# A linear-attention block between two sign-weight feed-forward layers: the output bias moved from TensorE to GpSimd, and the last LayerNorm moved from VectorE to ScalarE

## The chip, the cores and the metric

The kernel runs on the 8 NeuronCores of one Trainium2 chip, all with the same program and each on its own eighth of the batch: 4 sequences of 2048 tokens per core, 1024 features. A core has TensorE (matmul, with a separate row in the profile for its weight loads), VectorE (DVE in the profile), ScalarE (ACT), GpSimd (POOL), SyncE (SP, which here only issues transfers) and 16 DMA engines. The metric is the device time in microseconds of the slowest core; lower is better. The three runs of the kernel before took 1602.91, 1605.65 and 1706.86 us, median 1605.65 us.

## The reference, cut to what matters

```python
x = x + 0.5 * ffn(layernorm(x), weight)        # ffn: einsum with sign(weight)
x = x + attn(layernorm(x), Wq, bq, Wk, bk, Wv, bv, Wo, bo)
x = x + 0.5 * ffn(layernorm(x), weight)

def attn(x):                                    # 16 heads of 64
    Q, K, V = x @ Wq.T + bq, x @ Wk.T + bk, x @ Wv.T + bv
    Q, K = elu(Q) + 1, elu(K) + 1
    KV, Z = sum_n K[n,d] V[n,e], sum_n K[n,d]   # per sequence and head
    out = (Q @ KV) / (Q . Z + 1e-6)
    return out @ Wo.T + bo
```

LayerNorm has no gain and no offset: `(x - mean) / sqrt(var + 1e-5)`. In this text y1, y2 and y3 are the three values of `x` on the left, and u0, u1 and u2 the three normalised inputs in bf16. The change touches `+ bo` and the LayerNorm that makes u2 from y2.

## The kernel before, in words

A core's 8192 tokens are 64 tiles of 128 tokens (`NT = 64`). Tokens lie on the partitions; a tile is 128 x 1024. Five instruction streams, one for each engine, are written out by hand in the order in which they run. Nothing plans them: each `wait_ge` names a semaphore and a count, and an engine stands at a wait until it is met, with all that it has behind it.

**First phase** (a loop over `SLOTS`). For each tile: load x, LayerNorm, first feed-forward (16 matmuls into `pF`), y1 written to DRAM (`y1scr`, one 512 KB transfer from GpSimd's queue), LayerNorm, the Q, K and V projections (48 matmuls), phi(Q) written to DRAM (`qscr`), and K'V summed over a sequence. The activations are turned feature-major by transposing transfers from SP's queue.

**Second phase** (a loop over `t`, lines 171 to 188 on SP, 228 to 250 on GpSimd, 331 to 362 on VectorE, 416 to 421 on ScalarE, 497 to 524 on TensorE). It is a pipeline over tiles. In iteration t:

- TensorE does the numerator and denominator of tile t (lines 504 and 507, 8 + 8 small matmuls), then the output projection of tile t-2 (line 425 by way of 516: two halves of 512 columns, 8 matmuls each, and after each half one matmul of a single row, line 428, `ones_row` times `bor`, which adds bo to the sum in `pF`), then the second feed-forward of tile t-4 (16 matmuls, also line 425). Before these it waits for VectorE's attn of tile t-1, the transposed attn (`dAT`) and VectorE's y2 of tile t-3, and the transposed u2 (`dU2T`) and VectorE's y3 of tile t-5.
- VectorE does y3 of tile t-5 (line 337, reads `pO` and y2), u2 of tile t-3 (line 344, y2 minus mean times rstd, to bf16), the reciprocal of the denominator and attn of tile t (lines 348, 349, 352), y2 of tile t-2 (line 359, `pF` plus the reloaded y1 in `xt`), and that tile's mean and variance (lines 260, 261, 362, `mv2`, semaphore `vMv3`).
- ScalarE does only rstd of y2: Ln, then Exp (lines 368 and 370), semaphore `sR3`.
- SP issues the store of y3 (t-5), the transpose of u2 (t-3) and the transpose of attn (t), in that order, each after a wait for VectorE.
- GpSimd issues the reloads of y1 into `xt` (six buffers, `NX`; four tiles ahead, each after VectorE's y2 has freed its buffer, line 233), and every fourth tile the 1 MB reload of phi(Q).

The buffers around the change: `pF` and `pO` one each in PSUM, `xt` six, `y2` four, `u2` two, `u2fm` three, `attnfm` four. At the start GpSimd also loads the biases; `bk` is broadcast to all 128 partitions (512 KB), `bo` goes to one partition as bf16 (`bor`). VectorE, ScalarE and TensorE wait for all five bias transfers (`gBias`) before their first tile.

Of the kernel before, what the change touches and what calls it, by code (L numbers as in the profile page):

```python
# [7 lines left out]
F32 = mybir.dt.float32  # L8
# [7 lines left out]
D = 1024  # L16
P = 128
# [13 lines left out]
def build_nc():  # L31
# [20 lines left out]
    with es:  # L52
# [8 lines left out]
        bvb = sb("bvb", [P, 8, HD], F32)  # L61
        bor = sb("bor", [1, D], BF16)
        ones_row = sb("ones_row", [1, P], BF16)
# [25 lines left out]
        rs1 = sb("rs1", [P, 2, 1], F32)  # L89
        rs2 = sb("rs2", [P, 2, 1], F32)  # L90
        ddb = sb("ddb", [P, NH], F32)
        rdb = sb("rdb", [P, NH], F32)
# [37 lines left out]
        vQ, vKb, vPhiK, vKvz = sem("vQ"), sem("vKb"), sem("vPhiK"), sem("vKvz")  # L130
        vAttn, vY2, vMv3, vU2, vY3 = sem("vAttn"), sem("vY2"), sem("vMv3"), sem("vU2"), sem("vY3")
        sC, sR1, sR2, sR3, sEQ, sEK, sV = sem("sC"), sem("sR1"), sem("sR2"), sem("sR3"), sem("sEQ"), sem("sEK"), sem("sV")
        tF, tQ, tK, tV, tKV = sem("tF"), sem("tQ"), sem("tK"), sem("tV"), sem("tKV")
# [7 lines left out]
        def _(e):  # L141
# [29 lines left out]
            for t in range(NT + 6):  # L171
                o = t - 5
                if 0 <= o < NT:
                    e.wait_ge(vY3, o + 1)
                    e.dma_start(out=tok(out, o), in_=y3[:, o % 2, :]).then_inc(dOut[o % 2], 16)
                h = t - 3
                if 0 <= h < NT:
                    e.wait_ge(vU2, h + 1)
                    if h >= 3:
                        e.wait_ge(tF2, h - 2)  # L180
                    e.dma_start(out=u2fm[:, h % 3, :, :], in_=u2[:, h % 2, :],
                                transpose=True).then_inc(dU2T[h % 3], 16)
                if t < NT:
                    e.wait_ge(vAttn, t + 1)
                    if t >= 4:
                        e.wait_ge(tWo, t - 3)
                    e.dma_start(out=attnfm[:, t % 4, :, :], in_=attn[:, t % 2, :],
                                transpose=True).then_inc(dAT[t % 4], 16)
# [4 lines left out]
        def _(e):  # L193
# [13 lines left out]
                        in_=bvh[1:2, :].broadcast_to([64, D // 2])).then_inc(gBias, 16)  # L207
            e.dma_start(out=bor[:, :], in_=bo[:, :]).then_inc(gBias, 16)
            e.wait_ge(sSw, 6)
# [32 lines left out]
            for g in range(min(2, NG)):  # L242
                load_q(g)
            for t in range(min(NX - 2, NT)):
                load_y1(t)
            for t in range(NT):
                if t % 4 == 3 and t // 4 + 2 < NG:
                    load_q(t // 4 + 2)
                if t + NX - 2 < NT:
                    load_y1(t + NX - 2)  # L250

        vn = [0]
# [11 lines left out]
        def _(v):  # L264
# [66 lines left out]
            for t in range(NT + 6):  # L331
                o = t - 5
                if 0 <= o < NT:
                    v.wait_ge(tF2, o + 1)
                    if o >= 2:
                        v.wait_ge(dOut[o % 2], 16 * (o // 2))
                    v.scalar_tensor_tensor(y3[:, o % 2, :], pO, 0.5, y2[:, o % 4, :],  # L337
                                           ALU.mult, ALU.add).then_inc(vY3, 1)
                h = t - 3
                if 0 <= h < NT:  # L340
                    v.wait_ge(sR3, h + 1)
                    if h >= 2:
                        v.wait_ge(dU2T[(h - 2) % 3], 16 * ((h - 2) // 3 + 1))
                    v.tensor_scalar(u2[:, h % 2, :], y2[:, h % 4, :], mv2[:, h % 2, 0:1], rs2[:, h % 2, :],
                                    ALU.subtract, ALU.mult).then_inc(vU2, 1)
                if t < NT:
# [9 lines left out]
                if 0 <= w < NT:  # L356
                    v.wait_ge(tWo, w + 1)
                    v.wait_ge(dY1i[w % NX], 16 * (w // NX + 1))
                    v.tensor_tensor(y2[:, w % 4, :], pF[:, :], xt[:, w % NX, :], ALU.add).then_inc(vY2, 1)  # L359
                    v.wait_ge(vY2, w + 1)  # L360
                    bn_two(v, st2, y2[:, w % 4, :])
                    v.bn_aggr(mv2[:, w % 2, :], st2[:, :, :].rearrange("p a b -> p (a b)")).then_inc(vMv3, 1)  # L362
# [10 lines left out]
        def _(e):  # L373
# [42 lines left out]
            e.wait_ge(vU1, NT)  # L416
            for t in range(NT):
                e.wait_ge(vMv3, t + 1)
                if t >= 2:
                    e.wait_ge(vU2, t - 1)  # L420
                rstd(e, mv2[:, t % 2, 1:2], ln2[:, t % 2, :], rs2[:, t % 2, :], sR3)

        def proj_half(e, dst, lhs, w_sb, h, bias_row=None):
            for c in range(8):
                mm = e.matmul(dst, lhs(c), w_sb[:, c, h * 512:(h + 1) * 512], start=(c == 0),  # L425
                              stop=(bias_row is None and c == 7))
            if bias_row is not None:
                mm = e.matmul(dst, ones_row[0:1, :], bias_row[0:1, h * 512:(h + 1) * 512], start=False, stop=True)  # L428
            return mm

        @block.tensor
        def _(e):
# [64 lines left out]
            for t in range(NT + 4):  # L497
# [13 lines left out]
                if 0 <= w < NT:  # L511
# [3 lines left out]
                    for h in range(2):  # L515
                        mm = proj_half(e, pF[:, h * 512:(h + 1) * 512], lambda c: attnfm[:, w % 4, c, :], wo, h,
                                       bias_row=bor)
                    mm.then_inc(tWo, 1)
# [36 lines left out]
```

## Time and profile before

| | |
|---|---|
| runs, us | 1602.91, 1605.65, 1706.86; median 1605.65 |
| profiled execution, us | 1604.52, span 1603.0 on its slowest core (core 6) |
| spans of the other cores, us | 1586.4 to 1601.8 |
| TensorE busy | 1462.9 us, 91% of the span |
| VectorE busy | 1066.6 us, 67% |
| ScalarE busy | 333.1 us, 21% |
| GpSimd busy | 122.4 us, 8% |
| first phase, core 6 | to about 1030 us |
| second phase, core 6 | about 1030 to 1603 us |

The busy shares are averages over two phases with different work. A share of the DMA engines can pass 1, since it is the sum of the times of the packets, and packets overlap. The granted clock is that of TensorE, 1.00 being 2.4 GHz and 0.50 being 1.2 GHz.

### The profile page before, as it was taken

The numbers are of one execution on the slowest core, as the hardware profiler recorded it, in microseconds if no ns is written. First come the engines' busy times: TensorE is split into PE (matmuls) and PEld (weight loads), VectorE is DVE, ScalarE is ACT, GpSimd is POOL, SyncE is SP. The second block draws the span as 40 slices with busy tenths as digits, with TensorE's granted clock in tenths as the row PEclk, the third lists the DMA queues.
The fourth block names the chain that finished last, engine by engine and source line by source line (L and its number), as shares of the span: only waits on it lengthen the run. The fifth ranks groups of instructions, "written<-read, shape, count | busy, mean of one in ns | idle before, by whom it ended". The sixth has DMA issues, their size and how long they took to land.

```text
span 1603.0 us, 24761 instructions; the slowest of 8 cores (1586.4 to 1603.0 us)
## 1 busy us (share of the span) xinstructions
PE 1462.9 (91%) x8193; PEld 665.3 (42%) x8352; DVE 1066.6 (67%) x1746; ACT 333.1 (21%) x713; POOL 122.4 (8%) x229
## 2 busy tenths in 40 slices
PE   0477999999999999999999998689999999998998
PEld 0133444444444444444444444334444444443443
DVE  1275676777677677767776763467777777775775
ACT  2022333323333323333223323100000000000000
POOL 2010000000000000000000000100000000000000
PEclk9798999999999999999999999899999999999999
DMA  9977554455555645554445430578988888999863
GB/s 232 203 165 159 126 132 121 131 119 119 141 129 128 129 121 130 128 130 129 128 120 131 106 93 26 147 173 205 224 226 222 215 201 232 215 210 197 214 167 112
DMA packets 320365, 249.90 MB, mean 156 GB/s; under 512 B 276016, under 2 KB 276016, under 8 KB 318192
## 3 DMA queue, kind: packets, MB, share of 16 engines
q1 hardware_dynamic: 289920, 138.45, 41.7%
q0 software_dynamic: 30320, 109.86, 23.3%
q8 instruction: 69, 1.13, 0.3%
q14 instruction: 56, 0.46, 0.1%
HBM read 105.65 MB, written 83.89 MB: 118 GB/s over the span
## 4 chain that ended last, share of the span: by engine, by line
PE 86%; DMA 8%; DVE 4%; issue 2%; ACT 0%; SPq 0%; DVEq 0%; ACTq 0%
PE pR L425 40%; PE pF L425 27%; PE pR L475 13%; DMA u0fm<-u 3%; PE pF L428 2%; DMA attnfm<-attn 2%; PE pR L504 2%; PE pK L458 1%; DMA u2fm<-u 1%; DVE kvz L300 1%; DMA wo<-wfT 1%; PE pK L507 1%; DVE y L287 0%; DMA xt<-x 0%; DVE st L260 0%
## 5 line engine op out<-in xcount | busy, mean ns | idle before, releaser
L425 PE MATMUL pF<-sw,u0fm 128*128 128x512 bf16 x993 | 241.1, 393 | 81.9 <-DMA u0fm<-u 78.7
L425 PE MATMUL pF<-wo,attnfm 128*128 128x512 bf16 x1021 | 245.6, 383 | 13.3 <-DMA attnfm<-attn 11.9
L425 PE MATMUL pR<-wv,u1fm 128*128 128x512 bf16 x1023 | 231.2, 379 | 6.9 <-DVE phiQ L313 6.9
L425 PE MATMUL pR<-sw,u2fm 128*128 128x512 bf16 x963 | 228.8, 380 | 8.8 <-DVE y L337 3.1
L425 PE MATMUL pR<-wk,u1fm 128*128 128x512 bf16 x997 | 230.0, 379 | 1.5
L475 PE MATMUL pR<-u1fm,wq 128*128 128x512 bf16 x988 | 224.5, 379 | 7.4 <-issue 6.2
L368 ACT ACTIVATE ln<-mv,epsc 128x1 f32<-128x1 f32 x192 | 56.5, 294 | 674.1 <-DVE mv L362 527.0
L425 PEld LDWEIGHTS pF<-sw,u0fm 128*128 128x128 bf16 x1024 | 102.3, 100 | 210.9 <-issue 98.4
L287 DVE SCALAR_TENSOR_TENSOR y<-pF,xt 128x1024 f32<-128x1024 f32 x64 | 78.3, 1224 | 125.4 <-PE pF L425 125.4
L425 PEld LDWEIGHTS pR<-wv,u1fm 128*128 128x128 bf16 x1024 | 100.0, 98 | 128.4 <-issue 8.3
L425 PEld LDWEIGHTS pR<-wk,u1fm 128*128 128x128 bf16 x1024 | 100.2, 98 | 120.8
L425 PEld LDWEIGHTS pR<-sw,u2fm 128*128 128x128 bf16 x1024 | 95.0, 98 | 126.4 <-issue 20.7
L475 PEld LDWEIGHTS pR<-u1fm,wq 128*128 128x128 bf16 x1024 | 95.2, 98 | 111.3 <-issue 3.3
L425 PEld LDWEIGHTS pF<-wo,attnfm 128*128 128x128 bf16 x1024 | 90.8, 98 | 121.9 <-issue 32.2
L394 ACT ACTIVATE eq<-pR,bqs 128x512 bf16<-128x512 f32 x128 | 88.0, 687 | 249.5 <-PE pR L475 246.2
L359 DVE TENSOR_TENSOR y<-pF,xt 128x1024 f32<-128x1024 f32 x64 | 78.4, 1225 | 77.7 <-PE pF L428 77.7
L404 ACT ACTIVATE ek<-kb,neg 128x1024 bf16<-128x1024 bf16 x64 | 73.5, 1148 | 239.8 <-DVE kb L324 239.8
L337 DVE SCALAR_TENSOR_TENSOR y<-pR,y 128x1024 f32<-128x1024 f32 x64 | 78.4, 1225 | 48.1 <-PE pR L425 48.1
L313 DVE SCALAR_TENSOR_TENSOR phiQ<-pR,bq,eq 128x512 bf16<-128x512 f32 x128 | 96.1, 751 | 13.3
L260 DVE BATCH_NORM_STATS2 st<-y 128x6 f32<-128x512 f32 x128 | 88.9, 695 | 13.2
L324 DVE TENSOR_TENSOR kb<-pR,bk 128x512 bf16<-128x512 f32 x128 | 87.3, 687 | 12.1 <-PE pR L425 4.9
L352 DVE TENSOR_TENSOR attn<-pR,rdb 128x1024 bf16<-128x1024 f32 x64 | 78.4, 1225 | 18.5 <-DVE rdb L349 10.8
(60 smaller groups left out, 1003.0 us busy)
## 6 DMA issues: line engine op xcount, KB each, us to landing
xt<-x SPq DMA_DIRECT2D x64, 512.0 KB, 4.8
y1scr<-y POOLq DMA_DIRECT2D x64, 512.0 KB, 2.9
xt<-y1scr POOLq DMA_DIRECT2D x64, 512.0 KB, 5.2
out<-y SPq DMA_DIRECT2D x64, 512.0 KB, 4.0
qscr<-phiQ POOLq DMA_DIRECT2D x64, 256.0 KB, 3.6
phiQ<-qscr POOLq DMA_DIRECT2D x16, 1024.0 KB, 8.3
wo<-wfT SPq DMA_DIRECT2D x8, 512.0 KB, 9.1
wq<-wqT POOLq DMA_DIRECT2D x1, 2048.0 KB, 19.1
```

Of the source, the lines that this page charges most:

```text
L260: v.bn_stats(st[:, 0, :], src[:, 0:512])
L287: v.scalar_tensor_tensor(y1[:, f % 3, :], pF[:, :], 0.5, xt[:, f % NX, :], ALU.mult, ALU.add).then_inc(vY1, 1)
L313: v.scalar_tensor_tensor(phiQ[:, g % 2, c, :], pR[:, (6 * i + k) % 4, :], bq1[:, c:c + 1], eq[:, n % 2, :], ALU.add, ALU.max).then_inc(vQ, 1)
L324: v.tensor_tensor(kb[:, i % 2, h * 512:(h + 1) * 512], pR[:, (6 * i + 2 + h) % 4, :], bk1[:, h * 512:(h + 1) * 512], ALU.add).then_inc(vKb, 1)
L337: v.scalar_tensor_tensor(y3[:, o % 2, :], pO, 0.5, y2[:, o % 4, :], ALU.mult, ALU.add).then_inc(vY3, 1)
L352: v.tensor_tensor(attn[:, t % 2, :].rearrange("p (g e) -> p g e", e=HD), pN_heads, rdb[:, :].unsqueeze(2).broadcast_to([P, NH, HD]), ALU.m ...
L359: v.tensor_tensor(y2[:, w % 4, :], pF[:, :], xt[:, w % NX, :], ALU.add).then_inc(vY2, 1)
L368: e.activation(tmp, var, AF.Ln, bias=epsc[:, :]).then_inc(sC, 1)
L394: e.activation(eq[:, n % 2, :], pR[:, (6 * i + k) % 4, :], AF.Exp, bias=bqs[:, c:c + 1]).then_inc(sEQ, 1)
L404: e.activation(ek[:, i % 2, :], kb[:, i % 2, :], AF.Exp, bias=neg1[:, :]).then_inc(sEK, 1)
L425: mm = e.matmul(dst, lhs(c), w_sb[:, c, h * 512:(h + 1) * 512], start=(c == 0), stop=(bias_row is None and c == 7))
L475: mm = e.matmul(pR[:, (6 * i + k) % 4, :], wq[:, kc, c * P:(c + 1) * P], u1fm[:, g % 2, kc, :], start=(kc == 0), stop=(kc == 7))
```

## The change

bo is no longer added by TensorE. It is loaded at the start as a float32 tile broadcast to 128 partitions (`bob`), and GpSimd adds it in place to each reloaded y1 tile in `xt`; VectorE's y2 then waits for GpSimd's add (`gY1b`) instead of the reload. The two one-row matmuls of each tile are gone. The second-phase u2 leaves VectorE: ScalarE, after Ln and Exp, makes -rstd (Copy with scale -1), then nb = -rstd * mean (Identity with a scale from memory), then u2 = Identity(rstd * y2 + nb). SP's transpose of u2 waits for ScalarE (`sU2`). VectorE gets two waits ahead of the statistics of y2, for its own last `mv2` and for the u2 of two tiles before, which read the same `mv2`.

```diff
-        bor = sb("bor", [1, D], BF16)
+        bob = sb("bob", [P, D], F32)
...
-                    e.wait_ge(vU2, h + 1)
+                    e.wait_ge(sU2, h + 1)
...
-            e.dma_start(out=bor[:, :], in_=bo[:, :]).then_inc(gBias, 16)
+            e.dma_start(out=bob[:, :], in_=bo[0:1, :].broadcast_to([P, D])).then_inc(gBias, 16)
...
+            def add_bo(t):
+                e.wait_ge(dY1i[t % NX], 16 * (t // NX + 1))
+                e.tensor_tensor(xt[:, t % NX, :], xt[:, t % NX, :], bob[:, :], ALU.add).then_inc(gY1b, 1)
+
             for t in range(min(NX - 2, NT)):
                 load_y1(t)
+            for t in range(min(NX - 3, NT)):
+                add_bo(t)
             for t in range(NT):
                 if t % 4 == 3 and t // 4 + 2 < NG:
                     load_q(t // 4 + 2)
                 if t + NX - 2 < NT:
                     load_y1(t + NX - 2)
+                if t + NX - 3 < NT:
+                    add_bo(t + NX - 3)
...
-                h = t - 3
-                if 0 <= h < NT:
-                    v.wait_ge(sR3, h + 1)
-                    if h >= 2:
-                        v.wait_ge(dU2T[(h - 2) % 3], 16 * ((h - 2) // 3 + 1))
-                    v.tensor_scalar(u2[:, h % 2, :], y2[:, h % 4, :], mv2[:, h % 2, 0:1], rs2[:, h % 2, :],
-                                    ALU.subtract, ALU.mult).then_inc(vU2, 1)
...
-                    v.wait_ge(dY1i[w % NX], 16 * (w // NX + 1))
+                    v.wait_ge(gY1b, w + 1)
                     v.tensor_tensor(y2[:, w % 4, :], pF[:, :], xt[:, w % NX, :], ALU.add).then_inc(vY2, 1)
                     v.wait_ge(vY2, w + 1)
+                    if w >= 1:
+                        v.wait_ge(vMv3, w)
+                    if w >= 2:
+                        v.wait_ge(sU2, w - 1)
...
             for t in range(NT):
+                p = t % 2
                 e.wait_ge(vMv3, t + 1)
                 if t >= 2:
-                    e.wait_ge(vU2, t - 1)
-                rstd(e, mv2[:, t % 2, 1:2], ln2[:, t % 2, :], rs2[:, t % 2, :], sR3)
+                    e.wait_ge(sU2, t - 1)
+                rstd(e, mv2[:, p, 1:2], ln2[:, p, :], rs2[:, p, :], sC)
+                sn[0] += 1
+                e.wait_ge(sC, sn[0])
+                e.activation(nrs[:, p, :], rs2[:, p, :], AF.Copy, scale=-1.0).then_inc(sC, 1)
+                sn[0] += 1
+                e.wait_ge(sC, sn[0])
+                e.activation(nb[:, p, :], mv2[:, p, 0:1], AF.Identity, scale=nrs[:, p, :]).then_inc(sC, 1)
+                sn[0] += 1
+                e.wait_ge(sC, sn[0])
+                if t >= 2:
+                    e.wait_ge(dU2T[(t - 2) % 3], 16 * ((t - 2) // 3 + 1))
+                e.activation(u2[:, p, :], y2[:, t % 4, :], AF.Identity, scale=rs2[:, p, :],
+                             bias=nb[:, p, :]).then_inc(sU2, 1)
...
-        def proj_half(e, dst, lhs, w_sb, h, bias_row=None):
+        def proj_half(e, dst, lhs, w_sb, h):
             for c in range(8):
-                mm = e.matmul(dst, lhs(c), w_sb[:, c, h * 512:(h + 1) * 512], start=(c == 0),
-                              stop=(bias_row is None and c == 7))
-            if bias_row is not None:
-                mm = e.matmul(dst, ones_row[0:1, :], bias_row[0:1, h * 512:(h + 1) * 512], start=False, stop=True)
+                mm = e.matmul(dst, lhs(c), w_sb[:, c, h * 512:(h + 1) * 512], start=(c == 0), stop=(c == 7))
             return mm
```

## Rows read from the trace of the kernel before

**Rows 1.** The page's chain that ended last, by engine and by line.
```profile
PE 86%; DMA 8%; DVE 4%; issue 2%; ACT 0%; SPq 0%; DVEq 0%; ACTq 0%
```

**Rows 2.** Windows, core 6: stretch; PE, PEld, DVE, ACT, POOL busy; clock; DMA share; GB/s.
```profile
1200.00:1300.00 100.00, 99.37 (x586) 45.18 (x596) 74.76 (x108) 5.96 (x24) 7.96 (x15) 1.00 0.86 212
1024.80:1044.00 19.20, 3.61 (x48) 3.44 (x48) 8.41 (x26) 0.00 (x0) 3.13 (x6) 0.58 1.03 274
```

**Rows 3.** Timeline of TensorE over one tile: start us, duration us, line, operation, count.
```profile
1296.12 1.89 PE L425 MATMUL pF<-wo,attnfm 128*128 128x512 bf16 x8
1297.93 0.38 PE L428 MATMUL pF<-bor,ones_row 1*128 1x512 bf16 x1
1298.25 1.90 PE L425 MATMUL pF<-wo,attnfm 128*128 128x512 bf16 x8
...
1300.40 3.63 PE L425 MATMUL pR<-sw,u2fm 128*128 128x512 bf16 x15
1303.87 0.61 PE L504 MATMUL pR<-kvz,phiQ 128*128 128x128 bf16 x8
...
1304.52 0.81 PE L425 MATMUL pF<-wo,attnfm 128*128 128x512 bf16 x3
```

**Rows 4.** Timeline of the same tile on VectorE and ScalarE.
```profile
1300.65 1.23 DVE L359 TENSOR_TENSOR y<-pF,xt 128x1024 f32<-128x1024 f32 x1 [1.06 <-PE pF L428]
...
1303.36 0.21 DVE L362 BATCH_NORM_AGGREGATE mv<-st 128x2 f32<-128x12 f32 x1
...
1303.72 0.29 ACT L368 ACTIVATE ln<-mv,epsc 128x1 f32<-128x1 f32 x1 [7.81 <-DVE mv L362]
...
1304.11 0.20 ACT L370 ACTIVATE rs<-ln 128x1 f32<-128x1 f32 x1
1304.20 1.23 DVE L337 SCALAR_TENSOR_TENSOR y<-pR,y 128x1024 f32<-128x1024 f32 x1 [0.63 <-PE pR L425]
...
1305.35 0.80 DVE L344 TENSOR_SCALAR u<-y,mv,rs 128x1024 bf16<-128x1024 f32 x1
...
1306.07 0.17 DVE L348 TENSOR_SCALAR ddb<-pK 128x16 f32<-128x16 f32 x1
...
1306.76 1.23 DVE L352 TENSOR_TENSOR attn<-pR,rdb 128x1024 bf16<-128x1024 f32 x1 [0.17 <-DVE rdb L349]
```

**Rows 5.** Groups by line, ScalarE, whole span: count | busy us, mean ns | idle before.
```profile
L404 ACT ACTIVATE ek<-kb,neg 128x1024 bf16<-128x1024 bf16 x64 | 73.5, 1148 | 239.8 <-DVE kb L324 239.8
```

**Rows 6.** Waits, 1100 to 1500 us: us in total, times, longest.
```profile
POOL xt L234 <- DVE y L359: 341.6, 46, 14.5
```

**Rows 7.** Timeline of GpSimd at the start, and of two neighbours later.
```profile
1.47 3.67 POOL L200 MEMSET kvz<- 128x4096 bf16 x1
...
1152.55 0.53 POOL L240 DMA_DIRECT2D phiQ<-qscr  x1 [2.26 <-PE pK L507]
1152.71 0.87 DVE L344 TENSOR_SCALAR u<-y,mv,rs 128x1024 bf16<-128x1024 f32 x1
```

**Rows 8.** TensorE's waits for transposes, 1060 to 1560 us: total, times, longest.
```profile
PE pF L425 <- DMA attnfm<-attn: 5.4, 2, 4.1
PE pR L425 <- DMA u2fm<-u: 2.4, 2, 1.4
```

**Rows 9.** Transposes of u2, then of attn, 1100 to 1500 us: issue to landing.
```profile
DMA to landing us min/median/max: 3.4/5.3/15.8
...
DMA to landing us min/median/max: 3.0/4.8/18.8
```

**Rows 10.** Chain of waits at the first tile and at the change of phase: start, us, what.
```profile
27.71 19.16 DMA u0fm<-u
...
1033.31 10.60 DMA attnfm<-attn
```

**Rows 11.** DMA issues of the whole span: the broadcast bias, us to landing.
```profile
bk<-bk POOLq DMA_DIRECT2D x1, 512.0 KB, 8.7
```

More of the change, by code:

```diff
@@ L90, in build_nc @@
         rs2 = sb("rs2", [P, 2, 1], F32)
+        nrs = sb("nrs", [P, 2, 1], F32)
+        nb = sb("nb", [P, 2, 1], F32)
         ddb = sb("ddb", [P, NH], F32)
@@ L130, in build_nc @@
         vQ, vKb, vPhiK, vKvz = sem("vQ"), sem("vKb"), sem("vPhiK"), sem("vKvz")
-        vAttn, vY2, vMv3, vU2, vY3 = sem("vAttn"), sem("vY2"), sem("vMv3"), sem("vU2"), sem("vY3")
-        sC, sR1, sR2, sR3, sEQ, sEK, sV = sem("sC"), sem("sR1"), sem("sR2"), sem("sR3"), sem("sEQ"), sem("sEK"), sem("sV")
+        vAttn, vY2, vMv3, vY3 = sem("vAttn"), sem("vY2"), sem("vMv3"), sem("vY3")
+        sC, sR1, sR2, sU2, sEQ, sEK, sV = sem("sC"), sem("sR1"), sem("sR2"), sem("sU2"), sem("sEQ"), sem("sEK"), sem("sV")
+        gY1b = sem("gY1b")
         tF, tQ, tK, tV, tKV = sem("tF"), sem("tQ"), sem("tK"), sem("tV"), sem("tKV")
@@ L515, in _ @@
                     for h in range(2):
-                        mm = proj_half(e, pF[:, h * 512:(h + 1) * 512], lambda c: attnfm[:, w % 4, c, :], wo, h,
-                                       bias_row=bor)
+                        mm = proj_half(e, pF[:, h * 512:(h + 1) * 512], lambda c: attnfm[:, w % 4, c, :], wo, h)
                     mm.then_inc(tWo, 1)
```

## The prediction, made before the changed kernel was run

> **What bounds the kernel now.** I read the chain that ended last first: 86% of the span is TensorE [rows 1]. Then the windows, because the change acts on the second phase alone: in 100 us of its steady part TensorE is busy for 99.37 us at full clock, VectorE for 74.76, ScalarE for 5.96, while the DMA share is 0.86 [rows 2]. Then one tile of the timeline. The output projection of a tile starts at 1296.12 us and that of the next at 1304.52: the period is 8.40 us, and every stretch of it belongs to TensorE [rows 3]. So a stage of 64 periods is set by what TensorE issues, and a microsecond taken out of a period is worth 64 us, until VectorE, a transpose or GpSimd is later than the shorter period.
>
> **The two bias matmuls.** The duration shown, 0.38 us, overlaps its neighbours; what counts is starts. The first half of the projection starts at 1296.12, the second at 1298.25 and the second feed-forward at 1300.40: 4.28 us for 16 full matmuls and 2 bias matmuls [rows 3]. The feed-forward has the same 16 full matmuls in the same two halves, without a bias, and takes 1303.87 - 1300.40 = 3.47 us. The difference is 0.81 us a tile, 0.405 us for each bias matmul; 64 x 0.81 = 52 us. The period becomes 7.59 us.
>
> I take the gain on the path in full: in the first tiles and the drain a bias matmul also stands between the projection and the y2 that waits for it.
>
> **u2 leaves VectorE.** It costs 0.80 us there [rows 4] and TensorE was not waiting for it: by itself this is worth nothing, its cover being the rest of the period. What it does is keep VectorE in step. From y2 (1300.65) to the end of its statistics (1303.57) is 2.92 us; y3 to the end of attn is 3.79 us with u2 in it (1304.20 to 1307.99), and 3.07 without its 0.72 us of the sequence (1305.35 to 1306.07) [rows 4]. VectorE then has 5.99 us of work in 7.59. Next late, if VectorE slips: y2 must be done before the next projection starts, 4.12 us after the last one ended, and is done at 1.48, so 2.6 us are left; y3 has 2.6 us as well.
>
> **u2 on ScalarE.** Ln starts 0.15 us after the statistics, Exp 0.39 after Ln, and its own step is 0.30 with the gap [rows 4]. Copy is like Exp (0.30), Identity with a pointer like Ln (0.39). The 1024-wide Identity is not in the trace: nearest is 1.148 us for 1024 bf16 elements with a bias pointer [rows 5]; a second pointer adds 0.09, the difference of Ln and Exp, so 1.24. Bounds: 0.80, as on VectorE, to 2.3, twice the row. The chain ends 0.15 + 0.39 + 0.30 + 0.30 + 0.39 + 1.24 = 2.77 us after the statistics; before, u2 ended 2.58 after (1306.15). ScalarE is occupied for 2.8 of 7.59 us. The two new VectorE waits are for work of one and two tiles back: nothing.
>
> **The transposes.** These are what I expect to be late next. From the end of u2 to the feed-forward that reads it there were 11.05 us (1306.15 to 1300.40 + 16.80). It becomes 15.18 - 3.17 - 2.77 = 9.2 us. From attn to its projection 13.3 becomes 12.4 us. Landings are 5.3 and 4.8 us in the median but 15.8 and 18.8 at worst [rows 9], and in 500 us TensorE waited four times, 7.8 us together, for such late ones [rows 8]. Each of them comes out about 1.5 us worse (6 us), a few more cross the line, and part of it is caught up: I take 6 us. Bounds: 0, and 24 if each of the 16 reloads of phi(Q) makes one late by 1.5 us. SP's order is unchanged; its transposes of u2 and attn still become ready in that order (5.94 and 6.87 us after the projection's end), so SP's new wait holds nothing back.
>
> The DMA engines as a whole are not full: the same bytes in 7.59 us need 212 x 8.40 / 7.59 = 235 GB/s, and at the change of phase they moved 274 GB/s over 19 us [rows 2].
>
> **GpSimd's add.** No such instruction is in the trace. Below stands VectorE's add of the same shape, 1.23 us [rows 4]; above, 3.67 us for a memset of 4096 elements a partition [rows 7]. That is 0.92 us per 1024 written; an add reads two and writes one, three such passes are 2.75 us, which I take. GpSimd stands idle for 341.6 / 46 = 7.4 us of a tile, waiting for y2 [rows 6]: anything up to that is hidden. Behind the add's wait for a reload stand the next reload and, each fourth tile, phi(Q)'s; y1 is reloaded four tiles ahead and added three ahead, about 20 us before y2 needs it, so even a slow landing is covered. *The Trainium skill (GPSIMD Engine Reference, Performance versus the Vector engine) gives 4497 ns for an fp32 add of 2048 elements, and advises against such work there; half of it, an estimate, is 2.25 us, and the sum would be the same, since both are hidden.*
>
> **Start and change of phase.** bo becomes a second 512 KB broadcast like that of bk, which took 8.7 us to land [rows 11]. The first tile is on a chain of transfers (19.16 us for its transpose [rows 10]), so the extra 0.5 MB counts in full: at 274 GB/s 1.9 us, +2; bounds 0 and 8.7. At the change of phase the first transpose of attn waits 10.60 us [rows 10] beside six y1 reloads; now only four go out before GpSimd waits and adds. Two fewer, 1 MB, are 3.8 us at 274 GB/s: I take -2.5, bounds -3.8 and +2.75 (an add on the path).
>
> **Sum.** -52 + 6 + 2 - 2.5 = -46.5 us. The profiled execution took 1604.52 us with a span of 1603.0, 1.1 us under the median of 1605.65, so I set the change against the median: 1559 us, -2.9%.
>
> **Rivals.** (A) *Transposes take it back.* SP and the DMA rings carry the same work in 10% less time; a share of 0.86 becomes 0.95 [rows 2]. If half of the tiles wait 0.8 us, 32 x 0.8 = 26 us more than in the sum go: 1585. For: landings of 15.8 and 18.8 us [rows 9]. Against: 274 GB/s were possible. Chance 0.10.
>
> (B) *GpSimd's add holds VectorE,* the case on the slower side. If both need one way into SBUF and the add blocks a VectorE instruction for all its length, VectorE needs 5.99 us plus the add. It decides from an add of 2.41 us on, where the sum passes 8.40. At 2.75 us: 8.74 x 64 against 8.40 x 64 is +22 us, 1627; at 3.67 +81, 1686; more than 2% slower from 2.9 us on. For: u2 took 0.87 us instead of 0.80 where GpSimd was issuing a transfer [rows 7]. Against: 0.07 us is little, and that instruction leaves. *The Trainium skill (SBUF — State Buffer, Who interferes with whom) says that GpSimd and VectorE lock each other out for a whole instruction, but only where VectorE has two SBUF inputs or runs in a two-port mode. By that rule y2, y3 and attn, each with one input in PSUM, would not be held, and the time would be the forecast; no row here shows an add on GpSimd.* Chance 0.06.
>
> (C) *A bias matmul is worth one slot.* A full matmul takes 3.47 / 16 = 0.217 us [rows 3]; if the other 0.19 us belonged to the change of halves, it would stay, and 128 x 0.217 = 28 us go: 1583. Against: the feed-forward changes halves too and shows no such gap. *The Trainium skill (TensorE: Matmul & The Clock Gate, Back-to-back issue gap) prices a 512-column matmul at about 216 ns: 27.6 us, an estimate, the same case; the starts around the bias matmul show 0.405 us.* Chance 0.05.
>
> (D) *The change does not bring what it says:* the shorter period is lost to something I have no row for, or TensorE is granted a lower clock: about 1605. Chance 0.04.
>
> **How the numbers follow.** The forecast has 0.75, with its own range of 1548 (no late transposes, all of the gain at the change of phase) to 1578 (24 us of late transposes). What a measurement of this kernel tells from no change is about 2%, here 1573.5 us. Of the forecast 0.72 lies below it; A gives 0.02 more, and C 0.01: faster 0.75. Same: 0.03 of the forecast, 0.08 of A, 0.04 of C, 0.03 of B, 0.04 of D: 0.22. Slower: 0.03, from B. The range of 1547 to 1588 takes in the forecast, C and most of A, and leaves out B, D and the end of A, about 0.13.
>
> **What would show it.** Right: a period of 7.6 us between projections; halves 1.73 us apart; VectorE idle for about 1.6 us of a period, still waiting for TensorE; u2 ending about 2.8 us after its statistics; POOL busy for some 3 us of a tile and y2 never waiting for it. A: TensorE waits for transposes, more than 20 us in the phase. B: VectorE instructions that last longer than 1.23 or 0.69 us beside an add, and TensorE waiting for VectorE. C: halves still 1.9 us apart. The forecast is wrong if the second phase is not some 45 us shorter, wherever the time of the whole ends up.

## The result and the profile after

The changed kernel is slower where the forecast had it 2.9% faster: its time is 1.0167 times that of before, with an interval of 1.0099 to 1.0234. Ratios here compare undisturbed executions of both kernels. The profiled execution took 1635.73 us against 1604.52. The page of the changed kernel, its span, the chain by engine and by line, and its two large DMA queues (packets, MB, share of 16 engines):

```profile
span 1634.2 us, 25018 instructions; the slowest of 8 cores (1549.6 to 1634.2 us)
...
q1 hardware_dynamic: 289920, 138.45, 48.6%
q0 software_dynamic: 30432, 110.38, 24.1%
...
PE 72%; DMA 17%; DVE 5%; issue 2%; ACT 2%; SPq 1%; DVEq 0%; ACTq 0%
```

TensorE's share of the chain fell from 86% [rows 1] to 72%, that of transfers rose from 8% to 17%. The next thing to look at is the span line: the cores now differ by 85 us, where before they lay between 1586.4 and 1603.0. The spans and granted clocks of all cores of the changed kernel:

```profile
core 0: 1626.4 us, clock 0.966
core 1: 1566.9 us, clock 0.976
core 2: 1614.2 us, clock 0.968
core 3: 1576.9 us, clock 0.976
core 4: 1634.2 us, clock 0.966
core 5: 1549.6 us, clock 0.981
core 6: 1619.4 us, clock 0.971
core 7: 1577.2 us, clock 0.978
```

Core 5 did what was forecast, core 4 the opposite; the slowest core's time is the kernel's. On core 5, one tile of the timeline (start us, duration us, engine, line, operation, count, idle before and its releaser) shows the change as it was meant:

```profile
1249.00 0.21 DVE L370 BATCH_NORM_AGGREGATE mv<-st 128x2 f32<-128x12 f32 x1
...
1249.91 3.61 PE L446 MATMUL pF<-wo,attnfm 128*128 128x512 bf16 x16
...
1250.78 1.24 ACT L441 ACTIVATE u<-y,nb,rs 128x1024 bf16<-128x1024 f32 x1
...
1253.36 3.62 PE L446 MATMUL pR<-sw,u2fm 128*128 128x512 bf16 x16
...
1256.05 2.38 POOL L249 TENSOR_TENSOR xt<-xt,bob 128x1024 f32<-128x1024 f32 x1
...
1257.47 1.24 PE L446 MATMUL pF<-wo,attnfm 128*128 128x512 bf16 x5
```

The projection now takes 1253.36 - 1249.91 = 3.45 us instead of 4.28, the period is 1257.47 - 1249.91 = 7.56 us instead of 8.40 [rows 3], and u2 ends at 1252.02, 2.81 us after its statistics. On core 4 the same stage looks like this (timeline of TensorE):

```profile
1215.31 3.61 PE L446 MATMUL pF<-wo,attnfm 128*128 128x512 bf16 x16
1223.07 6.30 PE L446 MATMUL pR<-sw,u2fm 128*128 128x512 bf16 x16 [4.15 <-DMA u2fm<-u]
1229.21 0.61 PE L522 MATMUL pR<-kvz,phiQ 128*128 128x128 bf16 x8
...
1235.14 3.61 PE L446 MATMUL pR<-sw,u2fm 128*128 128x512 bf16 x16 [1.67 <-DMA u2fm<-u]
...
1239.24 1.02 PE L446 MATMUL pF<-wo,attnfm 128*128 128x512 bf16 x3
```

TensorE waits 4.15 us for u2's transpose, and then runs that feed-forward in 6.30 us instead of 3.62, because it comes out of the wait at the lower clock: the granted clock from 1223.07 to 1229.30 us is 0.56, close to the level of 1.2 GHz. A late transpose is paid for twice. The waits of core 4 between 1060 and 1560 us (total, times, longest), which answer to [rows 8] and [rows 6]:

```profile
POOL xt L237 <- DVE y L363: 259.0, 53, 10.8
...
POOL xt L249 <- DMA xt<-y1scr: 72.0, 23, 6.6
PE pR L446 <- DMA u2fm<-u: 53.6, 22, 10.3
...
PE pF L446 <- DMA attnfm<-attn: 17.4, 10, 3.3
```

7.8 us of waiting for transposes have become 71.0 us, in 32 waits instead of 4. On core 5 they are 11.0 us. On core 4, y2 never waits for GpSimd: its only releaser is the projection. Now the transposes themselves, u2's and then attn's, on core 4 from 1100 to 1500 us (time that SP spent issuing each in ns, min/median/max, and issue to landing; compare [rows 9]):

```profile
L184 SPq DMA_TRANSPOSE u2fm<-u x44: 1231/1978/9049, 1098.0 to 1496.9; - x44
...
DMA to landing us min/median/max: 3.5/8.9/20.9
...
L190 SPq DMA_TRANSPOSE attnfm<-attn x44: 1259/4206/8095, 1100.4 to 1499.2; - x44
...
DMA to landing us min/median/max: 3.3/11.2/18.9
```

The medians of 5.3 and 4.8 us [rows 9] are 8.9 and 11.2 now, and SP is held up in issuing (4.2 us in the median for one of attn's, 1.8 before). Last the windows, core 4 and then core 5 (columns as in [rows 2]):

```profile
core 4 of [0, 1, 2, 3, 4, 5, 6, 7], span 1634.2 us
...
1100.00:1200.00 100.00, 77.79 (x448) 37.14 (x458) 51.96 (x77) 20.41 (x46) 29.00 (x22) 0.91 1.11 180
1200.00:1300.00 100.00, 88.49 (x532) 42.88 (x540) 61.30 (x89) 25.15 (x58) 34.45 (x26) 0.95 1.08 201
```

```profile
core 5 of [0, 1, 2, 3, 4, 5, 6, 7], span 1549.6 us
...
1100.00:1200.00 100.00, 100.00 (x634) 49.84 (x632) 72.93 (x106) 30.04 (x66) 39.56 (x29) 1.00 1.06 251
1200.00:1300.00 100.00, 100.00 (x634) 49.91 (x633) 72.49 (x105) 29.11 (x65) 40.10 (x30) 1.00 0.96 241
```

A DMA share of 0.86 [rows 2] has become 1.08 to 1.11 on core 4, with *fewer* bytes moved: 180 to 201 GB/s instead of 212. (The same core before, over 1100 to 1500 us: 0.88 and 219 GB/s.) Its transfers are not short of work, they are behind. A tile moves 512 KB out, 512 KB of y1, 256 KB of phi(Q) and two transposes of 256 KB, 1.835 MB; at a period of 7.56 us that is 243 GB/s, at 8.40 us 218. Core 5 gets what it needs, core 4 does not. The share alone does not tell the two apart: core 5 shows 1.06 in one of its windows, at 251 GB/s and with TensorE busy throughout. The landings do: 4.9 and 4.7 us in the median on core 5 over 1100 to 1500 us.

### The profile page after: what moved, and what is told of

It reads as the page before. It is cut to its first block, busy times and chain, and to the rows that moved or that the text cites. A ratio compares the mean times of both kernels' runs of the same rounds, so it can differ in the third digit from the quotient of the medians.

```text
span 1634.2 us, 25018 instructions; the slowest of 8 cores (1549.6 to 1634.2 us)
## 1 busy us (share of the span) xinstructions
PE 1432.4 (88%) x8069; PEld 668.1 (41%) x8224; DVE 1019.1 (62%) x1682; ACT 444.2 (27%) x905; POOL 274.3 (17%) x293
## 3 DMA queue, kind: packets, MB, share of 16 engines
q8 instruction: 68, 1.11, 0.3%
## 4 chain that ended last, share of the span: by engine, by line
PE 72%; DMA 17%; DVE 5%; issue 2%; ACT 2%; SPq 1%; DVEq 0%; ACTq 0%
PE pR L446 35%; PE pF L446 21%; PE pR L493 13%; DMA u2fm<-u 12%; DMA u0fm<-u 3%; PE pK L476 1%; DVE kvz L311 1%; PE pR L522 1%; DMA wo<-wfT 1%; ACT u L441 1%; DVE y L363 1%; DVE st L271 1%; SPq L190 1%; DVE st L272 1%; DMA xt<-x 0%
## 5 line engine op out<-in xcount | busy, mean ns | idle before, releaser
L446 PE MATMUL pR<-sw,u2fm 128*128 128x512 bf16 x998 | 245.7, 398 | 58.8 <-DMA u2fm<-u 53.6
L446 PE MATMUL pF<-wo,attnfm 128*128 128x512 bf16 x990 | 235.5, 387 | 23.5 <-DMA attnfm<-attn 19.6
L446 PEld LDWEIGHTS pR<-sw,u2fm 128*128 128x128 bf16 x1024 | 102.3, 102 | 196.4 <-issue 91.5
L249 POOL TENSOR_TENSOR xt<-xt,bob 128x1024 f32<-128x1024 f32 x64 | 150.8, 2357 | 81.4 <-DMA xt<-y1scr 80.7
L446 PEld LDWEIGHTS pF<-wo,attnfm 128*128 128x128 bf16 x1024 | 97.1, 99 | 133.6 <-issue 31.4
L348 DVE SCALAR_TENSOR_TENSOR y<-pR,y 128x1024 f32<-128x1024 f32 x64 | 78.4, 1224 | 104.8 <-PE pR L446 104.7
L223 POOL DMA_DIRECT2D y1scr<-y x64 | 34.1, 534 | 607.5 <-DVE y L298 607.5
L363 DVE TENSOR_TENSOR y<-pF,xt 128x1024 f32<-128x1024 f32 x64 | 78.4, 1224 | 92.1 <-PE pF L446 92.1
```

The costliest lines, as they stand in the source:

```text
L223: e.dma_start(out=y1scr[f], in_=y1[:, f % 3, :]).then_inc(dY1o[f % 3], 16)
L249: e.tensor_tensor(xt[:, t % NX, :], xt[:, t % NX, :], bob[:, :], ALU.add).then_inc(gY1b, 1)
```

## The experiments

**Theory P (pace).** Both parts of the change are harmless in themselves. What hurts is the shorter period: it asks the transfers for more than they deliver in this mix, transposes come late, and TensorE pays the wait and the lower clock. **Rival G (GpSimd).** The add does the harm, by its waits, by holding VectorE, or in some other way. **Rival A'** *(u2 on ScalarE)*: the chain through ScalarE makes u2 late. The first four runs take the change apart. The edits are cut to the lines that matter. A ratio has its 95% interval behind it; a run without a ratio is one profiled execution.

**1. The add alone.** bo is added by GpSimd as in the changed kernel; u2 stays on VectorE.

```diff
-  e.activation(u2[:, p, :], y2[:, t % 4, :], AF.Identity, scale=rs2[:, p, :], bias=nb[:, p, :])
+  v.tensor_scalar(u2[:, h % 2, :], y2[:, h % 4, :], mv2[...], rs2[...], ALU.subtract, ALU.mult)
```

> The bias part alone: no bias matmuls, GpSimd adds bo to the reloaded y1, u2 stays on VectorE. Pace theory (a period of 7.56 us instead of 8.40 asks more of the transfers than they give, so transposes land late and TensorE stalls): like the changed kernel, even cores 1610 to 1640 us, odd cores 1550 to 1580, slowest core about 1.5% over before. ScalarE theory (u2 on ScalarE brings out, u2 and attn transfers closer together): all cores near 1560. GpSimd theory (the add behind each reload delays the next reload): like the changed kernel.

Measured: 1.0212 [1.0125, 1.0299], cores 1602.5 to 1640.2 us. The harm is in this part, and A' as its main cause falls. The odd cores, for which Theory P expected 1550 to 1580 us, are as slow as the even ones. One thing more shows here, in VectorE's groups on core 4 from 1060 to 1560 us (busy us, mean ns; 818 ns before for the same line):

```profile
L353 DVE TENSOR_SCALAR u<-y,mv,rs 128x1024 bf16<-128x1024 f32 x57 | 61.8, 1084 | 0.0
```

The timeline of the same core shows what lies behind that mean, at the longest of them:

```profile
1442.93 2.94 DVE L353 TENSOR_SCALAR u<-y,mv,rs 128x1024 bf16<-128x1024 f32 x1
1442.98 2.34 POOL L247 TENSOR_TENSOR xt<-xt,bob 128x1024 f32<-128x1024 f32 x1 [2.43 <-DMA xt<-y1scr]
```

On this core 17 of the 57 u2 run beside an add for 0.3 us or more, and each lasts 0.55 to 0.60 us plus the time that they share; the others last 0.80 to 0.91 us. y2, y3 and attn keep their length (1222, 1224 and 1225 ns against 1225). In the changed kernel u2 is no longer on VectorE, so this cannot be its cause. Kernel 1 is also worse in the mean of its cores (1619.8 us against 1595.6); how much of that the held u2 costs is not measured.

**2. u2 on ScalarE alone.** The bias matmuls stay, nothing is added by GpSimd.

```diff
-  e.tensor_tensor(xt[:, t % NX, :], xt[:, t % NX, :], bob[:, :], ALU.add)
+  e.matmul(dst, ones_row[0:1, :], bias_row[0:1, h * 512:(h + 1) * 512], start=False, stop=True)
```

> The LayerNorm part alone: u2 on ScalarE, the bias matmuls stay, no add on GpSimd; the period stays 8.40 us. Pace theory: like before, all cores 1585 to 1605. ScalarE theory: slower than before, even cores 1620 or more, with late transposes at the old period. GpSimd theory: like before.

Measured: 0.9978 [0.9946, 1.0010], cores 1588.9 to 1596.7 us. Costed at nothing, worth nothing, at the old period. At the short one, without an add, it makes no difference that is clear of noise either: the mean of the cores is 1567.9 us in kernel 3 and 1564.7 in kernel 5.

**3. Bias matmuls out, nothing instead** (bo left out, u2 on VectorE).

```diff
-  proj_half(e, pF[...], lambda c: attnfm[...], wo, h, bias_row=bor)
+  proj_half(e, pF[...], lambda c: attnfm[...], wo, h)
```

> The kernel before with the two bias matmuls of a tile taken out and nothing in their place; bo is left out of the sum. Period 7.56 us, u2 on VectorE, no add on GpSimd. Pace theory: as slow as the changed kernel, even cores 1610 to 1640. GpSimd theory and ScalarE theory: all cores about 1555, 3% faster than before.

Measured: 0.9896 [0.9786, 1.0006], cores 1548.0 to 1595.5 us. In this execution the best core has the forecast's gain and the slowest almost none; in another the slowest core took 1576.5 us. So part of the loss comes with the pace alone (P), but kernel 1 is 3% slower than this one, and the add is all that differs: part of it is G.

**4. The changed kernel at the old pace.** Two one-row matmuls of zeros are put back into each projection; add and ScalarE stay.

```diff
+  zer = sb("zer", [1, D], BF16)
-  proj_half(e, pF[...], lambda c: attnfm[...], wo, h)
+  proj_half(e, pF[...], lambda c: attnfm[...], wo, h, bias_row=zer)
```

> The changed kernel with two one-row matmuls of a row of zeros put back after each half of the projection, so that it has the add on GpSimd, u2 on ScalarE and the old period of 8.40 us. Pace theory: like before, 1590 to 1610, cores even, few late transposes. GpSimd theory and ScalarE theory: slower than before, even cores 1630 or more.

Measured: 1.0008 [0.9975, 1.0042], cores 1587.7 to 1595.6 us. Windows of core 4:

```profile
1100.00:1500.00 400.00, 397.38 (x2325) 179.97 (x2373) 260.61 (x380) 106.04 (x236) 144.63 (x107) 1.00 0.84 221
```

With 0.8 us of useless work in each tile the kernel is faster than without it. The DMA share is back at 0.84, the transposes land in 3.8 and 4.1 us, and TensorE waits for them for 2.2 us. At this pace the add costs nothing. P holds for that part; G needs the short period too.

**5. The changed kernel without the add** (bo left out).

```diff
-  add_bo(t + NX - 3)
-  v.wait_ge(gY1b, w + 1)
+  v.wait_ge(dY1i[w % NX], 16 * (w // NX + 1))
```

> The changed kernel without the add on GpSimd (bo is left out): u2 on ScalarE, no bias matmul, period 7.56 us. If the short period alone makes transposes late: like the kernel with the bias matmuls merely taken out, cores from 1548 to 1600 us. If the add on GpSimd makes it worse at that period, this one is better than the changed kernel on every pair of cores, most cores under 1585. If u2 on ScalarE is part of it: even cores over 1600.

Measured: 1597.01 us beside 1604.66 of the kernel before; cores 1544.9 to 1595.5 us, mean 1564.7.

**6. The add one tile later**, so that its wait for the reload ends sooner:

```diff
-  if t + NX - 3 < NT:
-      add_bo(t + NX - 3)
+  if t + NX - 4 < NT:
+      add_bo(t + NX - 4)
```

> The changed kernel with GpSimd adding bo two tiles ahead instead of three, so that the reload has two periods to land and GpSimd does not stand at it with the next reload and the reload of phi(Q) behind it. If that stand is what the add costs: cores as without the add, 1548 to 1600. If the add itself costs (its length, its traffic), or the pace alone: as the changed kernel, slowest core 1620 to 1640.

Measured: 1637.99 us, cores 1569.9 to 1636.5, mean 1598.5. Between 1060 and 1560 us core 4's GpSimd no longer waits for a reload ahead of the add, and the time is the same. So the wait is not what costs: a row like the 72.0 us of GpSimd's waits above looks guilty and is not. Against kernel 5, run on the same chip, the add is worth 34 us in the mean of the cores.

**7. More slack for u2's transposes:** the second feed-forward one tile later, four buffers instead of three.

```diff
-  u2fm = sb("u2fm", [P, 3, 8, P], BF16)
+  u2fm = sb("u2fm", [P, 4, 8, P], BF16)
-  o = t - 4
+  o = t - 5
```

> The changed kernel with the second feed-forward one iteration later (tile t-5 instead of t-4, four buffers of u2fm), so that a transpose of u2 has 16.7 us instead of 9.1 to land. If the landings are late but the transfers keep up on the average: TensorE's waits for u2 go, the waits for attn stay, slowest core 1570 to 1600. If the transfers do not keep up at all: no gain, 1620 to 1640, the queue only grows longer.

Measured: 1611.40 us, between the two ranges expected; all cores 1595.6 to 1609.8, the split is gone, and core 4's four windows move 203 to 236 GB/s at a share of 1.05 to 1.13. TensorE no longer waits for u2's transposes but for attn's (45.6 us, 16 times). Slack moves the wait; the transfers stay behind.

**8. One core alone**, the other seven idle:

```diff
-  run_bass_kernel_spmd(nc, in_maps, core_ids=list(range(NCORE)))
+  run_bass_kernel_spmd(nc, in_maps[:1], core_ids=[0])
```

> The changed kernel on one core alone, the other seven idle. If the late transposes come from what the cores share: 1545 to 1560 us, no late transposes, landings of 3 to 5 us. If a core's own transfers are too many for it: 1600 or more, with the same late landings.

Measured: span 1580.2 us, again between the two ranges, with waits of 25.6 and 20.8 us for the two transposes, share 1.09, 211 GB/s. So a core's own transfers already come late without neighbours; beside them the even cores lose up to 54 us more, and the odd ones up to 31 us less.

**9 to 11. What fills the DMA engines.** All three start from kernel 7. In 9 the add is left out; in 10 the reloads of phi(Q) beyond the first two groups (TensorE uses old ones); in 11 all transposes of u2 but four.

```diff
 # 9
-  add_bo(t + NX - 3)
 # 10
-  load_q(t // 4 + 2)
 # 11
+  if h < 4:
       e.dma_start(out=u2fm[:, h % 4, :, :], in_=u2[:, h % 2, :], transpose=True)
```

> e7_more_slack without GpSimd's additions in the second phase (bo left out); the one more buffer of slack for u2's transposes stays. Two theories. (1) The additions take throughput from the transfers themselves: with them e7 moved about 212 GB/s at 1.83 MB a tile, a period near 8.65 us on every core, spans 1596 to 1610; without them the transfers keep up with a period of 7.56 us (242 GB/s) or nearly, and the spans are 1545 to 1570. (2) The additions only shift when things happen, and the mix of copies and transposes has a ceiling near 212 GB/s by itself: the spans stay at 1596 to 1610.

> e7_more_slack without the reloads of phi(Q) after the second group: TensorE uses the first two groups' phi(Q) again, so that a tile's traffic loses 256 KB of plain copies of 1.83 MB, 14%. If the DMA engines' limit is bytes, whatever they are, the period that they allow falls from 8.65 us to 8.65 x 0.86 = 7.44 us, under TensorE's 7.56, and the spans come to about 1545 to 1555. If transposes fill the engines and copies are the small part (at 274 GB/s 256 KB of copies take 0.96 us), it falls to about 7.7 us and the spans to about 1560 to 1570. If the limit is not the DMA engines' time but each transpose's own latency behind its issue, the spans stay near 1596 to 1610.

> e7_more_slack with only the first four transposes of u2: TensorE multiplies these four again for all later tiles (still waiting until each u2 is written), so that a tile's traffic loses 256 KB of transposes, the same bytes as the kernel without phi(Q)'s reloads loses in copies. If bytes are the limit: 7.44 us a tile, so TensorE's 7.56, spans 1545 to 1555, as there. If transposes are the dear part: clearly shorter landings than there (attn's transpose under 5 us), spans 1545 to 1550. If the add on GpSimd holds something other than the transfers: spans stay above 1580.

Measured, cores: 1544.4 to 1584.1 us (9), 1537.0 to 1547.3 (10), 1540.0 to 1557.5 (11); kernel 10 took 1548.89 us. 14% less traffic of either kind and, with the add kept, the gain is all there: in 10 and 11 core 4 is at full clock with DMA shares of 0.83 and 0.73. Copies and transposes relieve the period alike; the share tells them apart, and by it a KB of transposes is the dearer. Without the add the traffic is unchanged and most of the loss is gone as well: 233 GB/s instead of 213 on core 4, and a mean of the cores of 1562.7 us instead of kernel 7's 1604.2.

**12 and 14. The add in the first phase,** where the transfers have room, just ahead of the store of y1; 12 with the changed kernel's buffers, 14 with kernel 7's slack. Everything is computed.

```diff
+  e.wait_ge(vU1, f + 1)
+  e.tensor_tensor(y1[:, f % 3, :], y1[:, f % 3, :], bob[:, :], ALU.add)
   e.dma_start(out=y1scr[f], in_=y1[:, f % 3, :])
...
-  add_bo(t + NX - 3)
```

> The changed kernel with bo added by GpSimd in the first phase, to y1 just before its store to DRAM, and nothing on GpSimd but DMA issues in the second phase. All of reference is computed. If the additions hurt only where the transfers are near their ceiling (second phase), this should come out as e5_scalar_u2_no_bias did, which left bo out: cores 1545 to 1597, slowest core 1570 to 1597, ratio 0.98 to 0.995. If GpSimd's 64 x 2.36 us in the first phase stretch VectorE's work there (e1 showed 820 to 1070 ns for u2 beside such an add), the first phase grows by up to 64 x 0.25 = 16 us and the ratio is 0.995 to 1.01. If it was bo's arithmetic beside the reloads that mattered not at all, and the split by core is chance: ratio near 1.017 as the changed kernel.

> e12_add_in_first_phase with e7's one more buffer of slack for u2's transposes: all of the reference, bo added by GpSimd in the first phase. If e9 shows what the second phase then takes: cores 1545 to 1585, ratio 0.980 to 0.990, below e12's 0.994. If the slack only moves the backlog elsewhere: as e12, 0.990 to 0.998.

Measured: 0.9938 [0.9902, 0.9975] and 0.9876 [0.9832, 0.9920]; cores 1561.5 to 1598.7 and 1549.9 to 1584.7 us. Both are faster than the kernel before, 14 by more, though by less than 2%. The first phase has room, but the add is not free there: the second phase's first matmul starts at 1038.5 to 1044.3 us on the cores of kernel 12, and at 1030.0 to 1035.1 in the changed kernel. VectorE is not the reason: u1 keeps its 804 ns, and it does not meet the add, which waits for it. The time goes at the start: TensorE of core 4 is busy for 99.5 us from 60 to 200 us where it was 110.4, while from 200 to 1000 us both have 781 to 782 us.

**13, 16, 18 and 17. What in the add?** From kernel 9 (no add). 13 has one addition a tile on GpSimd that belongs to nothing and for which nobody waits; 16 has two; 18 has one, of one partition instead of 128; 17 has two operations of that size on ScalarE.

```diff
 # 13 (16: twice)
+  e.tensor_tensor(y1[:, 0, :], y1[:, 1, :], bob[:, :], ALU.add)
 # 18
+  e.tensor_tensor(y1[0:1, 0, :], y1[0:1, 1, :], bob[0:1, :], ALU.add)
 # 17, on ScalarE, twice
+  e.activation(y1[:, r, :], y1[:, 2, :], AF.Identity, scale=rs2[:, p, :], bias=nb[:, p, :])
```

> e9_slack_no_add with one addition a tile on GpSimd, of the same shape and type, that belongs to nothing: it adds bo to a tile of the first phase's y1 buffer and writes it to another that nobody reads (bo is left out of the result, as in e9). Two theories. (1) GpSimd's addition in itself takes from the rate of the transfers: spans 1596 to 1610 on every core, as e7_more_slack, and a period near 8.65 us. (2) The additions cost because they stand in the chain of the reloaded y1 (reload, addition, y2, next reload): spans 1544 to 1584, as e9.

> As e13_scratch_adds with two such additions a tile, 4.7 us of GpSimd in each. By (1) the loss grows with the additions: one took the spans from about 1562 (e9's middle) to about 1600, 38 us, so two give about 1630 to 1645. By (2) nothing: 1544 to 1584.

> e13_scratch_adds with the addition of one partition instead of 128: the same 1024 elements in a row, so about the same time on GpSimd, and 1/128 of the bytes. If the bytes that GpSimd moves in SBUF take from the transfers: 1544 to 1584, as e9. If its time or its instructions do: 1590 to 1616, as e13.

> e9_slack_no_add with two operations a tile on ScalarE that belong to nothing, each reading a 128x1024 fp32 tile of SBUF and writing another (about 2 x 1.24 us, 1 MB of reading and 1 MB of writing a tile against the 1 MB and 0.5 MB of e13's addition on GpSimd), behind u2 where nobody waits for them. If any engine's traffic in SBUF takes from the transfers: spans 1595 to 1615, as e13. If it is GpSimd: 1544 to 1584, as e9.

Measured, cores and their mean: 13: 1578.3 to 1616.5, 1600.7; 16: 1589.5 to 1628.4, 1612.1; 18: 1585.4 to 1622.9, 1595.7; 17: 1554.2 to 1586.0, 1571.8; kernel 9 had a mean of 1562.7. Kernel 9 ran on one chip, 13 and 16 on a second, 17 and 18 on a third; the kernel before has means of 1591.8 to 1599.0 us on them. Each number is one execution, and repeated executions of kernel 12 have means that differ by 9 us. Windows of core 4, of 9, 13, 18 and 17:

```profile
1100.00:1500.00 400.00, 383.39 (x2366) 191.93 (x2413) 276.99 (x403) 111.76 (x250) 33.12 (x63) 0.98 1.03 233
```

```profile
1100.00:1500.00 400.00, 359.77 (x2163) 175.49 (x2162) 247.96 (x361) 100.58 (x225) 137.34 (x101) 0.94 1.11 208
```

```profile
1100.00:1500.00 400.00, 363.49 (x2245) 179.67 (x2243) 255.97 (x374) 105.04 (x235) 141.72 (x105) 0.97 1.12 214
```

```profile
1100.00:1500.00 400.00, 377.52 (x2373) 188.03 (x2371) 271.69 (x397) 226.23 (x345) 32.93 (x62) 0.99 1.05 226
```

The fifth number is GpSimd's busy time, the fourth ScalarE's. An addition that has nothing to do with the data costs as much as the real one, and one that touches 1/128 of the bytes in the same time (2347 ns) costs nearly as much. Two more operations a tile on ScalarE cost little: on the same chip, 17 and 18 are 24 us apart in the mean. So what costs is that GpSimd is busy with an addition, not the bytes it moves in SBUF and not the addition's place in the chain. It does not grow in proportion: the second addition cost 11 us, little more than executions differ by, where the first cost 38. The 1630 to 1645 us expected of 16 was missed: its mean is 1612.1, and its slowest core 1628.4.

By what way is open. The reloads are in the queue that the page calls software_dynamic, those that GpSimd issues. The Trainium skill (DMA: Bandwidth & Descriptors, SWDGE vs HWDGE vs iDMA) says that descriptors of such transfers are written by processors inside GpSimd, and those of transfers issued from SP are not. A GpSimd busy with an addition would then serve its own reloads late. The traces of kernels 13, 4 and 10 speak against this as the whole answer. Landings of y1's reloads on core 4 from 1100 to 1500 us, in kernel 13 and then in kernel 4:

```profile
DMA to landing us min/median/max: 3.5/10.2/14.9
```

```profile
DMA to landing us min/median/max: 3.4/3.8/7.8
```

In 13 the reloads are late (5.2 us in the median in kernel 9), but so are SP's transposes of u2 (9.4 us against 6.0). In kernel 4, with an addition right behind each reload, the reload lands in 3.8 us, sooner than the 4.6 us of the kernel before; in kernel 10, at the short period, in 3.9. So in these two, where the transfers keep up, the addition delays no reload. Nor does it move the issues by much: a reload of phi(Q) goes out 2.9 us after the reload ahead of it in kernel 13, and 2.6 us in kernel 9. The run with the reloads issued by another engine and the additions kept was not made.

**15. Less traffic and no add in the second phase.** As 14, and GpSimd's addition writes bf16: y1 goes to DRAM and back at half the size, rounded to bf16. This is a lower precision for the residual.

```diff
-  y1scr = nc.dram_tensor("y1scr", [NT, P, D], F32, kind="Internal").ap()
+  y1scr = nc.dram_tensor("y1scr", [NT, P, D], BF16, kind="Internal").ap()
-  e.tensor_tensor(y1[:, f % 3, :], y1[:, f % 3, :], bob[:, :], ALU.add)
+  e.tensor_tensor(y1h[:, f % 3, :], y1[:, f % 3, :], bob[:, :], ALU.add)
```

> As e14_first_phase_add_slack, and y1 goes to DRAM and back in bf16: GpSimd's addition in the first phase writes bf16, 256 KB a tile are written in the first phase and reloaded in the second where it was 512 KB. The second phase's traffic is then that of e10_slack_fewer_copies (1.57 MB a tile), without the additions there. If the transfers' rate is the bound: TensorE's 7.56 us a tile on every core, spans 1530 to 1550, ratio 0.955 to 0.968. If GpSimd's conversion to bf16 in the first phase holds VectorE longer, or the first phase's transposes suffer otherwise: 0.97 to 0.99.

Measured: 0.9640 [0.9597, 0.9684], all cores 1537.0 to 1547.7 us. Windows of core 4:

```profile
1100.00:1500.00 400.00, 399.89 (x2543) 199.93 (x2542) 291.35 (x424) 118.45 (x265) 33.29 (x62) 1.00 0.86 204
```

TensorE is busy throughout at full clock, and the DMA share is the 0.86 of the kernel before [rows 2], at a period that is 10% shorter. This is the gain that the bias matmuls had to give, 52 us in the mean of the cores (1542.5 against 1594.9). Of the versions that keep y1 in fp32, 14 is the best.

## Why the prediction was wrong

**The step that failed** is this one: "The DMA engines as a whole are not full: the same bytes in 7.59 us need 212 x 8.40 / 7.59 = 235 GB/s, and at the change of phase they moved 274 GB/s over 19 us [rows 2]." The 274 GB/s were moved while six y1 reloads were under way, mostly plain copies: 4.78 of 5.25 MB were in GpSimd's queue, which carries no transposes here. In the second phase's mix core 4 moved 180 to 212 GB/s with a backlog (share 1.07 to 1.11), and 233 GB/s without the add in kernel 9 (1.03). The DMA share stood in the same row and said 0.86: at 8.40 / 7.59 of the rate it becomes 0.95, which the prediction worked out, under rival A, and then set aside for the 274. The row was also the lowest of its neighbours. The same view of core 6 before has, in the windows from 1100 and from 1400 us:

```profile
1100.00:1200.00 100.00, 97.96 (x578) 44.52 (x589) 72.61 (x107) 5.96 (x24) 7.43 (x14) 1.00 0.94 220
...
1400.00:1500.00 100.00, 93.79 (x537) 41.97 (x547) 67.86 (x100) 5.46 (x22) 7.44 (x14) 0.97 1.00 200
```

By the same ratio these come to 1.04 and 1.11. A mean share near 1 leaves little for bursts such as the 1 MB of phi(Q) each fourth tile; that is an argument, and no run moved the same traffic without the bursts. Nor is 1 a wall: core 5 moved 251 and 241 GB/s, more than the 235 that the step asked for. The step failed in taking for granted on all cores what one of them reached.

**Rival A was the mechanism** ("transposes take it back", 0.10, 1585 us), and its price was much too small. It let half of the tiles wait 0.8 us, 26 us beside the 6 of the sum. On core 4 it was 32 waits with 71.0 us in all, 2.2 us each, and the lower clock after them was in no term of the sum. From the first second feed-forward to the end of the span core 4 takes 1634.2 - 1066.66 = 567.5 us; in the profiled execution of before it was 1603.0 - 1063.61 = 539.4. That is +28 where the sum had -52 + 6 = -46 us for this stage, a shortfall of 74 us. Without the wait that ends at 1066.66 (7.8 us; 1.0 before) the waits grew from 6.8 to 63.2 us, 50 us more than the 6 allowed. The other 24 us I put down to the clock: 0.91 and 0.95 in the two windows of core 4 shown against 1.00, and 2.7 us in the one feed-forward shown. TensorE's busy time agrees: 492.8 us in this stretch of core 4, where the 521.6 us of before less 64 x 0.83 would be 468.5.

**The add was costed at nothing, and its cover was the wrong one.** GpSimd's idle time did hide the instruction (2.36 us, taken as 2.75), and y2 never waited for it. What it costs goes another way: the transfers' rate at the short period, 24 to 41 us in the mean of the cores by kernels 5 to 7, 9, 13, 17 and 18, and nothing at the old period by kernel 4. The prediction had no row for that, and none of its rivals was this; D, a loss to something without a row, left room for it at 1605 us without naming a mechanism. How the add lowers the rate stays open.

**What was right.** The bias matmuls: 0.83 us a tile (4.28 - 3.45) for 0.81, period 7.56 for 7.59, so rival C is out. u2 on ScalarE: 2.81 us for 2.77, the Identity 1.24 for 1.24, and worth nothing by kernel 2. Start: the first transpose on the chain lands at 29.80 + 19.77 = 49.57 us against 27.71 + 19.16 = 46.87 [rows 10], +2.7 for +2. The change of phase: attn's first transpose lands in 6.23 us instead of 10.60 [rows 10], -4.4 for -2.5; but the first transpose of u2 after it takes 12.10 us instead of 8.29, and gives it back. Rival B, VectorE held by the add: out in the changed kernel, where y3 and attn keep their 1.22 to 1.23 us in the 45 cases on core 4 in which they run beside an add; y2 does not meet one there. With all that core 5 ends at 1549.6 us, inside the forecast's own range of 1548 to 1578. The forecast was one of a core whose transfers keep up. (The lower end of that range is not quite what its terms give: 1605.65 - 52 + 2 - 3.8 = 1551.9 us.)

## What to carry to other kernels

Before taking time out of a period, multiply the DMA share of that same stage by the ratio of the periods, over the whole stage and not its quietest stretch; a rate seen in another stage, with another mix of copies and transposes, is no reserve. If the product comes near 1, take traffic out with the time, or put the new work into a stage that has room: kernel 15 did both and kept the whole gain, and kernels 10 and 11, with less traffic alone, kept it too. And look at all cores: the mean span of the changed kernel is 1595.6 us, that of before 1594.9, so a slower slowest core can hide a gain that half of the cores have.

## What the runs showed of the hardware that was not expected

GpSimd's arithmetic lowers the rate of the core's transfers when these are near their limit: 233 to 208 GB/s on core 4 with one 2.37 us addition a tile (kernels 9 and 13), 214 with one on a single partition. At the old period, or with 14% less traffic, it does not (kernels 4, 10 and 11).

An add on GpSimd does hold VectorE, but of the 1024-wide operations beside it only u2, which has one input and its output in SBUF and takes 818 ns in the mean without an add. On core 4 in kernel 1 it lasted, when an add ran beside it for 0.3 us or more, about 0.56 us plus the time that they shared, up to 2.94 us. y3 and attn, each with an input in PSUM, kept their 1.22 us even where the add covered them whole; y2 met an add only once in 58 times, and kept its length too. The Trainium skill (SBUF — State Buffer, Who interferes with whom) says that the two lock each other out only where VectorE has two SBUF inputs or runs in a two-port mode. For y3 and attn the trace agrees; that u2 runs in such a mode would fit, and no row says so.

The even cores lost most (1614 to 1634 us, the odd ones 1550 to 1577), again with the add a tile later (kernel 6), but not with the add alone (kernel 1) and not with more slack (kernel 7). One core alone took 1580.2 us. Why the even cores lose more stays open.
